# Attention pass of a graph network: each edge block gathered once into a ring, and copied to its group by SyncE

**Trace summary.** The page is one execution under the profiler, slowest core; times in us unless marked ns, Lnnn a source line. Parts: engine busy times, 40 slices in busy tenths (PEclk is TensorE's granted clock), DMA queues, the critical chain, the costliest instruction groups (busy, mean ns, idle before and its releaser), DMA issues. The chain is left out here.

```text
span 7094.4 us, 76893 instructions
## 1 busy us (share of the span) xinstructions
PE 4341.4 (61%) x20888; PEld 3336.3 (47%) x20888; DVE 2806.9 (40%) x7853; ACT 2437.3 (34%) x5139; POOL 3815.0 (54%) x3978
## 2 busy tenths in 40 slices
PE   1666666655534334467777784555555556578877
PEld 1445445452324223247676773555555554244444
DVE  2455445463333223243222254555555555122223
ACT  2443444411100000133233353444444443455655
POOL 6445555515476665536666625555555532466663
PEclk6777777767756556787667687777777777799989
DMA  4222222224112111401111114333433431111111
GB/s 109 77 78 81 80 79 85 80 63 161 29 44 48 47 46 40 139 27 51 51 51 51 51 52 135 115 111 112 112 112 109 117 89 38 39 54 53 53 52 35
DMA packets 410652, 524.27 MB, mean 74 GB/s; under 512 B 102840, under 2 KB 295012, under 8 KB 409852
## 3 DMA queue, kind: packets, MB, share of 16 engines
q0 software_dynamic: 126592, 262.15, 13.6%
q1 hardware_dynamic: 280956, 256.84, 11.9%
q10 hardware_dynamic: 2689, 0.36, 0.0%
HBM read 469.69 MB, written 49.28 MB: 73 GB/s over the span
## 5 line engine op out<-in xcount | busy, mean ns | idle before, releaser
L1912 POOL DMA_INDIRECT arena<-tab_x,idx_a x880 | 837.8, 952 | 827.5 <-PE PS L2138 440.0
L810 POOL DMA_INDIRECT arena<-tab,idx_a x784 | 751.2, 958 | 677.8 <-DVE att L1028 450.1
L551 POOL DMA_INDIRECT arena<-tab_rel,idx_b x758 | 724.9, 956 | 500.6 <-issue 204.5
L1218 POOL DMA_INDIRECT arena<-tab_rel,idx_b x750 | 730.1, 973 | 425.0 <-issue 221.5
L1323 POOL DMA_INDIRECT arena<-tab_h,idx_a x686 | 664.6, 969 | 420.3 <-issue 196.3
L2138 PE MATMUL PS<-arena 128*128 128x129 f32 x1760 | 346.9, 357 | 651.1 <-ACT arena L2174 601.9
L1414 PE MATMUL PS<-arena,H 128*128 128x512 f32 x1200 | 595.7, 650 | 193.0 <-ACT arena L1360 140.4
L1268 PE MATMUL PS<-arena,att 128*128 x1664 | 345.2, 344 | 534.7 <-issue 500.0
L2138 PEld LDWEIGHTS PS<-arena 128*128 128x128 f32 x1760 | 294.1, 252 | 708.5 <-ACT arena L2174 653.9
L1268 PEld LDWEIGHTS PS<-arena,att 128*128 128x128 f32 x1664 | 299.0, 250 | 581.3 <-issue 580.8
L666 DVE TENSOR_TENSOR arena<-arena,PS 128x128 f32 x832 | 239.7, 288 | 706.9 <-DMA arena<-tab_rel,idx_b 439.1
(11 more groups left out here) (424 smaller groups left out, 8377.3 us busy)
## 6 DMA issues: line engine op xcount, KB each, us to landing
arena<-pair_d SPq DMA_DIRECT2D x220, 256.0 KB
arena<-tab_u SPq DMA_DIRECT2D x880, 64.0 KB
arena<-drel_rows SPq DMA_DIRECT2D x104, 512.0 KB
tab_rel<-arena SPq DMA_DIRECT2D x50, 512.0 KB
arena<-tab_rel,idx_b POOLq DMA_INDIRECT x1508
arena<-tab_x,idx_a POOLq DMA_INDIRECT x880
arena<-tab,idx_a POOLq DMA_INDIRECT x784
arena<-tab_h,idx_a POOLq DMA_INDIRECT x686
```

Of the source, the lines that this page charges most:

```text
L551: pool.indirect_dma_start(out=G[:, o:o + D], out_offset=None, in_=table, in_offset=bass.IndirectOffsetOnAxis(ap=idx_row[:, c:c + 1], axis= ...
L810: pool.indirect_dma_start(out=G[:, o:o + 136], out_offset=None, in_=tab0, in_offset=bass.IndirectOffsetOnAxis(ap=idx_src[:, 8 * s + k:8 * ...
L1218: pool.indirect_dma_start(out=G[:, o:o + D], out_offset=None, in_=table, in_offset=bass.IndirectOffsetOnAxis(ap=idx_row[:, c:c + 1], axis= ...
L1912: pool.indirect_dma_start(out=self.G[:, o:o + D], out_offset=None, in_=tab_x, in_offset=bass.IndirectOffsetOnAxis(ap=idx_pair[:, 4 * g + u ...
```

**Starting point.**

| what | us |
|---|---|
| median of 3 runs | 7084.79 |
| lowest and highest run | 7069.79 and 7087.26 |
| the profiled execution's own time | 7096.06 |
| its span in the profile | 7094.4 |
| TensorE matmul busy | 4341.4 |
| GpSimd busy | 3815.0 |
| VectorE busy | 2806.9 |
| ScalarE busy | 2437.3 |
| indirect DMAs of the pass (880), GpSimd busy | 837.8 |
| GpSimd idle just ahead of those | 827.5 |

**Reference program.**

```python
q = (x @ Wq + bq).reshape(n, H, C)
k = (x @ Wk + bk).reshape(n, H, C)
v = (x @ Wv + bv).reshape(n, H, C)
alpha = jnp.einsum('ehc,ehc->eh', q[dst], k[src]) / jnp.sqrt(jnp.float32(C))
amax = jax.ops.segment_max(alpha, dst, num_segments=n)
ex = jnp.exp(alpha - amax[dst])
denom = jax.ops.segment_sum(ex, dst, num_segments=n)
attn = ex / (denom[dst] + EPS_SOFTMAX)
out = jax.ops.segment_sum(attn[:, :, None] * v[src], dst, num_segments=n)
```

**Change tried.** The ring of gathered groups becomes a ring of 128 blocks (with three more places, so that four blocks in a row are never cut by the ring's end). GpSimd gathers each of the 782 blocks once, in 196 groups of four blocks, 18 of them a second time for the spare places: 800 gathers. For each group of four pairs SyncE copies four neighbouring blocks from that ring into one of six places `G`. A pair's block lies at a distance of 0 to 3 in those four, which TensorE loads as a register value. `G`, U, DB, MK, XT, PT, PB and T move out of the arena to X, H, HT, att, wgt and extra, and X and HT are stored to DRAM ahead of the pass and loaded behind it; H is loaded from its table. The source rows by pair (their gathers, store, load and transposes in earlier stages) fall away.

```diff
-        class PairGathers:
-            RG, W, AHEAD = 12, 129, 6
...
-            def gather(self, pool, g):
-                for u in range(4):
-                    o = ((g % self.RG) * 4 + u) * self.W
+        class BlockGathers:
+            RB, MORE, W, AHEAD, GROUPS, RL = 128, 3, 129, 6, -(-NB // 4), 12
...
+            def places(self, h):
+                blocks = range(4 * h, min(4 * h + 4, NB))
+                return ([(c, c % self.RB) for c in blocks]
+                        + [(c, self.RB + c % self.RB) for c in blocks if c >= self.RB and c % self.RB < self.MORE])
+
+            def gather(self, pool, h):
+                for c, place in self.places(h):
                     pool.indirect_dma_start(
-                        out=self.G[:, o:o + D], out_offset=None, in_=tab_x,
-                        in_offset=bass.IndirectOffsetOnAxis(ap=idx_pair[:, 4 * g + u:4 * g + u + 1], axis=0)
-                    ).then_inc(self.full[g % self.RG], 16)
+                        out=self.G[:, place * self.W:place * self.W + D], out_offset=None, in_=tab_x,
+                        in_offset=bass.IndirectOffsetOnAxis(ap=idx_block[:, c:c + 1], axis=0)
+                    ).then_inc(self.full[h % self.RL], 16)
...
         def stage_attention(pairs):
-            NG, RG, RU, W = PR // 4, pairs.RG, 6, pairs.W
+            NG, RG, RU, W = PR // 4, 6, 6, pairs.W
...
+            BLOCKS = pairs.G
+            G = X[:, 0:RG * 4 * W]
+            U = [H[:, 512 * i:512 * (i + 1)] for i in range(RU)]
+            DB = [HT[:, 512 * i:512 * (i + 1)] for i in range(3)]
+            MK = [HT[:, 1536 + 512 * i:2048 + 512 * i] for i in range(3)]
+            XT, PT, PB_ = ([att[:, o + 512 * i:o + 512 * (i + 1)] for i in range(2)] for o in (2912, 4096, 5120))
...
                     for g in range(NG):
                         if g >= 3:
                             sp.wait_ge(mask_done, g - 2)
                         sp.dma_start(DB[g % 3], rows[0:1, 512 * g:512 * (g + 1)].to_broadcast([P, 512])
                                      ).then_inc(s_db[g % 3], 16)
+                        at = nc.values_load(pairs.at[0:1, g:g + 1], engines=[mybir.EngineType.SP], min_val=0,
+                                            max_val=pairs.RB - 1)
+                        groups = nc.values_load(pairs.need[0:1, g:g + 1], engines=[mybir.EngineType.SP], min_val=1,
+                                                max_val=pairs.GROUPS)
+                        if g >= RG:
+                            sp.wait_ge(sum_done, 2 * (g - RG + 1))
+                        sp.wait_ge(s_landed, groups)
+                        o = (g % RG) * 4 * W
+                        sp.dma_start(G[:, o:o + 4 * W], BLOCKS[:, bass.ds(at * W, 4 * W)]).then_inc(s_g[g % RG], 16)
                         tiles = load_tiles(mybir.EngineType.SP, npair, 4 * g, TN - 1)
...
+                    sp.wait_ge(t_done, NG)
+                    sp.dma_start(HT[:], ht_keep).then_inc(s_keep, 16)
+                    sp.wait_ge(s_keep, 16)
...
-                    for g in range(pairs.AHEAD, NG):
-                        if g >= RG:
-                            pool.wait_ge(sum_done, 2 * (g - RG + 1))
-                        pairs.gather(pool, g)
+                    for h in range(pairs.AHEAD, pairs.GROUPS):
+                        last = pairs.places(h)[-1][0]
+                        if last >= pairs.RB:
+                            pool.wait_ge(turn_done, min(last - pairs.RB + TN - 1, PR - 1) // 4 + 1)
+                        pairs.gather(pool, h)
+                        pairs.landed(pool, h - 1)
+                        pool.sem_inc(s_landed, 1)
...
                     def turn(g):
-                        pe.wait_ge(full[g % RG], 64 * (g // RG + 1))
+                        pe.wait_ge(s_g[g % RG], 16 * (g // RG + 1))
...
                     def scores(g):
+                        at = load_tiles(mybir.EngineType.PE, pairs.delta, 4 * g, 3)
                         pe.wait_ge(xt_done, g + 1)
...
-                                                   XT[g % 2][:, u * P:(u + 1) * P], start=True, stop=True)
+                                                   XT[g % 2][:, bass.ds(at[u] * P, P)], start=True, stop=True)
...
                     def sums(g):
+                        at = load_tiles(mybir.EngineType.PE, pairs.delta, 4 * g, 3)
                         pe.wait_ge(pb_done, g + 1)
...
-                                                       start=True, stop=True)
+                                ins = nc.tensor.matmul(PS[:, b:b + W], PB_[g % 2][:, u * P:(u + 1) * P],
+                                                       G[:, bass.ds(at[u] * W + o, W)], start=True, stop=True)
```

More of the change, by code:

```diff
@@ L86, in build @@
         idx_src, idx_row = idx_a[:, 0:K], idx_b[:, 0:2 * ST]
-        idx_pair, npair = idx_a[:, 0:PR], idx_b[0:1, 0:PR]
-        idx_last = idx_a[:, 0:2 * ST]
+        npair = idx_b[0:1, 0:PR]
+        idx_block = idx_a[:, 0:2 * ST]
         drel = sb("drel", [P, K])
@@ L121, in build @@
         pair_d = dram("pair_d", [PR, P])
-        pair_s = dram("pair_s", [PR, P])
+        pair_eb = dram("pair_eb", [PC, PB], I32)
+        x_keep, ht_keep = dram("x_keep", [P, NW]), dram("ht_keep", [P, NP])
         edge_sum = dram("edge_sum", [P, NW])
@@ L190, in stage_norm @@
             s_cen, s_sq, s_var, s_std, s_h, s_t = (sem(name + x) for x in ("_cen", "_sq", "_var", "_std", "_h", "_t"))
-            s_e, s_o, s_te, s_ix = (sem(name + x) for x in ("_e", "_o", "_te", "_ix"))
+            s_e, s_o, s_te = (sem(name + x) for x in ("_e", "_o", "_te"))
             N0 = 23000
@@ L210, in _ @@
                     def _(sp):
-                        then.sync(sp, s_h)
+                        then.sync(sp, s_h, s_te)
                     @block.gpsimd
@@ L529, in _ @@
                     ahead.sync(sp)
+                    sp.dma_start(idx_block, t["src_t"]).then_inc(s_ew, 16)
                     sp.wait_ge(s_ones, 1)
@@ L540, in _ @@
                                          ).then_inc(attr_full[q], 16)
-                    sp.wait_ge(s_ew, 48)
+                    sp.wait_ge(s_ew, 64)
                 @block.gpsimd
@@ L565, in _ @@
                     turns.scalar(act)
-                    ahead.scalar_last(act)
                     for s in range(SETS):
@@ L599, in _ @@
                     turns.tensor(pe)
-                    ahead.tensor_last(pe)
                     features(0)
@@ L611, in _ @@
                         pe.wait_ge(landed, groups)
-                        if s == 0:
-                            pe.wait_ge(ahead.s_b7e, 4)
                         if s == 0:
@@ L653, in _ @@
                         if s == 24:
-                            dve.wait_ge(s_ew, 48)
+                            dve.wait_ge(s_ew, 64)
                             dve.tensor_tensor(v3(X[:]), v3(X[:]), bc_mid(EDGE_W[2], NT), ALU.add)
@@ L1834, in __init__ @@
             def __init__(self):
-                self.s_w, self.s_sr, self.s_pr, self.s_b7, self.s_b7e = (
-                    sem("qw_" + x) for x in ("w", "sr", "pr", "b7", "b7e"))
+                self.s_w, self.s_pr, self.s_b7, self.s_b7e = (sem("qw_" + x) for x in ("w", "pr", "b7", "b7e"))
                 o = 4096
@@ L1871, in tensor @@
                                  ).then_inc(self.s_b7, 1)
-            def tensor_last(self, pe):
-                pe.wait_ge(self.s_sr, 16)
-                for half in range(2):
-                    for u in range(4):
-                        c, b = 4 * half + u, 512 * half + u * PB
-                        ins = nc.tensor.transpose(PS[:, b:b + PB], self.src[:, c * P:(c + 1) * P], ident[0:PB, 0:PB])
-                    ins.then_inc(self.s_b7, 1)
             def scalar(self, act):
@@ L1903, in __init__ @@
             def __init__(self):
                 o = TN4 * self.W
-                self.G = A[:, o:o + self.RG * 4 * self.W]
-                self.ahead_end = o + self.AHEAD * 4 * self.W
-                self.full = [lasting_sem(f"a_g{q}") for q in range(self.RG)]
-            def gather(self, pool, g):
-                for u in range(4):
-                    o = ((g % self.RG) * 4 + u) * self.W
-                    pool.indirect_dma_start(
-                        out=self.G[:, o:o + D], out_offset=None, in_=tab_x,
-                        in_offset=bass.IndirectOffsetOnAxis(ap=idx_pair[:, 4 * g + u:4 * g + u + 1], axis=0)
-                    ).then_inc(self.full[g % self.RG], 16)
+                self.G = A[:, o:o + (self.RB + self.MORE) * self.W]
@@ new lines, in __init__ @@
+                assert o + self.AHEAD * 4 * self.W <= 16000
+                o += (self.RB + self.MORE) * self.W
+                self.delta = A[0:1, o:o + PR].bitcast(I32)
+                assert o + PR <= ARENA
+                self.full = [lasting_sem(f"a_l{q}") for q in range(self.RL)]
+                self.at = att[0:1, 6144:6144 + PR // 4].bitcast(I32)
```

(92 more changed lines are left out.)

20 lines of the change are left out of this document (4 added, 16 removed).

**Effect.** Run time stayed within half a per cent, down by 0.48%.

The changed kernel takes 7,051.97 us (median of 9 runs) where the kernel before, timed beside it, takes 7,084.38 us (10 runs): a ratio of 0.9952, 95% interval 0.9938 to 0.9965. It is faster by half a per cent.

What follows compares the result with a forecast made beforehand. The prediction took the cycle of TensorE's four steps and ScalarE's copy to bound the pass. Register loads 88 us, stores and reloads 10 us, less 8 us for source rows, summed to +90 us: 7,175 us, range 6,850 to 7,310 us.

Steps and rivals of the forecast that it cites:

- GpSimd waits for a full ring, so fewer gathers save nothing.: Attention pass: GpSimd waits 184 us in 600 on its full ring, so cutting 880 gathers to 800 saves nothing by itself.
- the cycle of TensorE's four steps and ScalarE's copy: Attention pass: this cycle sets the pace, about 7.05 us a group, 1,551 us in all; TensorE's sums wait 255 us.
- TensorE's register loads add 0.4 us a turn, 88 us.: Attention pass: TensorE's offset loads before the scores are not hidden, those before the sums mostly are; 0.4 us per group, 88 us.
- SyncE's copy stays inside its waits.: Attention pass: SyncE's two loads and a copy per group fit its waits of 2.5 us each, 209 us in 84 groups.
- Stores and reloads cost 10 us, the dropped source rows save 8 us.: Stores and reloads of X, H and HT expose 10 us; source rows no longer gathered save 8 us.
- The other side: Attention pass: VectorE's 187 us of waits are late gathers, then hidden; SyncE limits at 6.0 us, 6,860 us; faster: chance 0.38.

**Why the prediction was wrong.**

The main cause of the measured outcome: while GpSimd issues indirect DMAs (the gathers) in a long unbroken burst (starts less than 1.6 us apart), TensorE and SyncE hardly get on. Beside 49 gathers without a gap TensorE was busy 5.5 us of 60, and 41.2 us of 60 without gathers. In the kernel before, turns of the loop (one turn works one group of four pairs) took 4.87 us beside one to four gathers in a row and beside five to eight 9.92 us, and 89 of 219 turns were of the second kind. The change shortened the bursts: turns beside more than four fell from 90 (908 us) to 28 (431 us). Turns beside short bursts or none became more (50 + 141 where there were 8 + 121) and each dearer (5.89 in place of 4.87 us beside one to four), which gave back 444 of the 477 us, so the pass gained only 34 us and the kernel 0.5%. That the bursts are what costs, and not the number of gathers, two runs show: the kernel before with all 880 gathers and a pause of useless work after every four took 6,937 us (ratio 0.976), and the changed kernel with its 800 gathers in bursts of eight took 7,340 us (ratio 1.032).

**"GpSimd waits for a full ring, so fewer gathers save nothing."** This is the step that failed. The first half is right: a group's gathers were issued some 60 us ahead of its transposes, and GpSimd idled 828 us before the change. But an engine that waits can still cost time by what it does when it works. With 80 of the 880 gathers left out and nothing else changed, the kernel before took 6,970 us, a ratio of 0.984, where the prediction put the saving at nothing. A turn without any gather takes 4.6 us; the prediction took the mean of 7.05 us for the pace of the cycle of TensorE's four steps and ScalarE's copy, and did not ask why turns of 9.6 and 4.5 us (transposes from 5103.85, 5113.42 and 5117.95 us) took each other's place in the trace of the kernel before. TensorE's waits for ScalarE's copy, on which it rested, were long where TensorE's own semaphores, for which the copy waits, came late.

**"TensorE's register loads add 0.4 us a turn, 88 us."** Too large, and for the whole kernel wrong in sign. Turns without gathers took 4.61 us before (8 turns) and 4.78 us after (50 turns), so the loads and all else that was added cost some 0.17 us there, 37 us over the pass. Without the loads the changed kernel took 7,168 us, 116 us more than with them. What the traces show beside it: turns beside bursts of 5 to 8 gathers rose from 19 to 47. That the loads help because they stretch the turn towards GpSimd's 5.03 us for four gathers, so that GpSimd meets a wait after four, is read from these counts; the runs with a pause and with bursts of eight show the effect of such a gap, not where it comes from here.

**"SyncE's copy stays inside its waits."** Held where nothing else slows SyncE: with six DMAs a turn instead of five, turns of 4.57 us follow each other in the changed kernel beside no gathers, at 160 GB/s.

**"Stores and reloads cost 10 us, the dropped source rows save 8 us."** The direction was right: 6.7 us more in the stages behind the pass, 14.3 us less in the stage that gathered these rows.

**The other side, "late gathers, hidden by the ring of 128, and then SyncE as the limit at 6.0 us a turn, 6,860 us".** The sign was right and the reason not. The gathers were not late: those issued from 5099.39 us on had moved their last packet by 5110.3 us, some 50 us ahead of their use. The waits put down to a DMA that were followed up ended when TensorE's own semaphores rose (transposes recorded to 5104.45 us, semaphore at 5107.92 us). On such readings the Trainium skill, "Perfetto Trace Analysis", section "Summary: the profiler window per engine type", has the end of a TensorE record as an estimate; the 3.5 us between the two in this trace fit that and do not prove it. SyncE was no limit at 6.0 us either, as the turns of 4.57 us show.

**What neither side had:** the deep ring has a price of its own. At its start it lets GpSimd issue 100 gathers without a gap, and the first five turns of the changed kernel take 143 us where they took 37 us before.

**What to carry to other kernels.**

An engine off the critical path is free only if its work does not slow the others: before its work is called free, set turns beside it against turns without it, as the trace has both. Where GpSimd gathers beside a TensorE loop, bound the length of its unbroken bursts (here four, with some 1.3 us between) rather than the number or the lead of the gathers; a deeper ring can lengthen them. The pause has its price too: with it GpSimd's own step, 6.15 us a turn, became the pace, where a turn without gathers takes 4.6 us. A mean time per turn that hides two kinds of turns is not a pace.

**What the runs showed of the hardware.**

The hold-up shows in SyncE's steps and in TensorE's semaphores. SyncE's steps in the changed kernel with eight gathers in a row (start us, length us, step; from the trace), the burst beginning at 5099.56 us:

```
5101.185  0.029  MOVE
5101.245  0.364  DMA_DIRECT2D
5101.640  0.037  FUSED_REGOPS
...
5106.009  0.691  TENSOR_LOAD
5106.714  1.407  FUSED_REGOPS
5108.139  0.712  SEQ_ASSERT
...
5111.610  0.037  FUSED_REGOPS
5111.683  0.029  MOVE
5111.743  0.337  DMA_DIRECT2D
```

Register steps of 0.03 us become steps on a grid of 0.70 us, some three gathers into the burst, and are back at 0.03 us two us after its end. Four gathers in a row are not free either: in the changed kernel's pass, the share of such steps of SyncE (MOVE, FUSED_REGOPS and SEQ_ASSERT) that took over 0.5 us is 1% beside the first gather of a burst, 4% beside the second, 18% beside the third, 40% beside the fourth and 64% (16 of 25) beside the sixth. That, and 119 bursts of just four where the kernel before had 31, fits its dearer turns beside short bursts; no run isolates it.

Beside the 100 gathers without a gap at the start of the changed kernel's pass, where the starts of SyncE's steps lie mostly 1.4 us apart, TensorE's four transposes back (eight instructions) took 11.9 us by their semaphores, so about 1.5 us each. VectorE and ScalarE kept their speed (four steps of VectorE in 1.13 us, 1.12 us without gathers; ScalarE's copy 0.59 and 0.57 us). The hold-up ended some 15 us after the last of the 100 gathers (done at 4401.85 us, its last packet at 4403.0 us; SyncE's steps short again from 4416.97 us), and less than 2 us after a burst of eight, as if something were still being worked off.

Whether TensorE's work is late, or only the word of its end, is open. At the end of that hold-up the semaphores of transposes, scores and transposes back rose within 0.15 us (4417.04 to 4417.20 us), though these steps keep TensorE busy for some 2.4 us in a turn without gathers; so at least some of that work was done before its semaphore rose. What TensorE and SyncE share with GpSimd here, no run shows. Slower transfers of instructions do not show: in the kernel with eight in a row, the packets of the instruction queue q14 took 309 ns (median of 20) beside gathers five to eight, and 432 ns (median of 40) more than 4 us from any gather's start.

Part of the cost is TensorE's clock, and it was not separated: the granted clock was 0.76 in 900 us of the pass of the kernel before, 0.83 in 800 us after the change and 0.97 in 900 us without the pass's gathers, and after a burst of eight TensorE started again at 0.50.

The Trainium skill, "SBUF — State Buffer", section "Who interferes with whom", gives TensorE SBUF ports that it shares with no engine, and says that a DMA never contends with a compute engine. No run here shows whether a port takes part; the trace shows TensorE held up beside GpSimd's gathers all the same, with 5.5 us of work in 60.
